# Capacity experts: the output product transposed, its blocks turned back on TensorE, the last two blocks finished singly

### Which function is being tuned?

```python
expert_input = jnp.einsum('tec,td->ecd', sec_mask, tokens)         # 8 experts, 160 slots, 128 wide
h = jax.nn.relu(jnp.einsum('ecd,edf->ecf', expert_input, w1))      # F = 512
expert_output = jnp.einsum('ecf,efd->ecd', h, w2)
out = jnp.einsum('tec,ecd->td', combine_weights, expert_output)
...
x = _layernorm(x + _L1_ffn_ref(x, ...), axis=-1)
```

### What does the change do?

The output product is transposed: the second weights stand in PE and the 160 hidden columns of the expert move, four matmuls into one bank. The bank is one of the two that the turned inputs used. ACT copies the 160 columns to memory (`c_y_t`), and PE turns each block of 128 slots back once all its experts are there, one step of the loop later. DVE then works on the turned block as before. The last two blocks, so far one pair, form a step of their own each; POOL computes their two powers first and then scatters both.

```diff
--- before.py
+++ after.py
@@ -2143,6 +2143,7 @@
         xe = sb("c_xe", [P, CH, XW], F32)
         xe_t = sb("c_xe_t", [P, SLOTS1], F32)
         hid = [sb(f"c_hid{k}", [P, FC, CAP], F32) for k in range(2)]
+        y_t = sb("c_y_t", [P, SLOTS1], F32)
         y = sb("c_y", [P, CH, D], F32)
         res = sb("c_res", [P, CH, D], F32)
         st = sb("c_st", [P, CH, 6], F32)
@@ -2155,27 +2156,19 @@
         y_ps = [bank(f"c_y_ps{k}") for k in range(2)]
         hid_ps = [ctx.enter_context(nc.psum_tensor(f"c_hid_ps{k}", [P, 2, 512], F32)) for k in range(2)]
         xe_in = m.quarter_in
-        xt_mm, xt_out, h_mm, relu_done, y_mm, y_out, steps_done, tokens_done, out_ready, out_rows = (sem(n) for n in (
-            "xt_mm", "xt_out", "h_mm", "relu_done", "y_mm", "y_out", "steps", "tokens_done", "out_ready", "out_rows"))
-        var_ready, rstd_ready, o_mm = sem("var_ready"), sem("rstd_ready"), sem("o_mm")
+        xt_mm, bank_out, h_mm, relu_done, y_mm, y_out, steps_done, tokens_done, out_ready, out_rows = (sem(n) for n in (
+            "xt_mm", "bank_out", "h_mm", "relu_done", "y_mm", "y_out", "steps", "tokens_done", "out_ready", "out_rows"))
+        var_ready, rstd_ready, yt_mm = sem("var_ready"), sem("rstd_ready"), sem("yt_mm")
         block = ctx.enter_context(nc.Block())
 
         LOADS = [(0, 2), (2, 5), (5, 8), (8, CH)]
         columns = lambda q: slice(LOADS[q][0] * P, LOADS[q][1] * P)
         loads_of = lambda e: next(q for q in range(4) if LOADS[q][1] * P >= (e + 1) * CAP)
 
-        def pieces_of(e):
-
-            found, at = [], e * CAP
-            while at < (e + 1) * CAP:
-                row = at % P
-                size = next(s for s in (P, 64, 32) if row % s == 0 and at + s <= (e + 1) * CAP)
-                found.append((at // P, row, size, at - e * CAP))
-                at += size
-            return found
-
         last_of = [(P * (c + 1) - 1) // CAP for c in range(CH)]
-        PAIRS1 = [(2 * i, 2 * i + 2) for i in range(CH // 2)]
+        TURNS = [[c for c in range(CH) if last_of[c] == e] for e in range(E1)]
+        PAIRS1 = [(0, 2), (2, 4), (4, 6), (6, 8), (8, 9), (9, CH)]
+        yt_ps = [xt_ps[k][:, 0:CAP] for k in range(2)]
 
         @block.sync
         def _(sp):
@@ -2189,13 +2182,13 @@
             def rows_t(q):
                 pe.wait_ge(xe_in[q], 32)
                 if q >= 2:
-                    pe.wait_ge(xt_out, q - 1)
+                    pe.wait_ge(bank_out, q - 1)
                 for i, c in enumerate(range(*LOADS[q])):
                     mm = nc.tensor.transpose(xt_ps[q % 2][:, i * P:(i + 1) * P], xe[:, c, 0:D], m.ident[:, :])
                 mm.then_inc(xt_mm, 1)
 
             def hidden(e):
-                pe.wait_ge(xt_out, loads_of(e) + 1)
+                pe.wait_ge(bank_out, loads_of(e) + 1)
                 if e >= 2:
                     pe.wait_ge(relu_done, e - 1)
                 for f in range(FC):
@@ -2203,22 +2196,19 @@
                                           m.e_w1[:, e, f * P:(f + 1) * P], xe_t[:, e * CAP:(e + 1) * CAP], start=True, stop=True)
                 mm.then_inc(h_mm, 1)
 
-            def output(e):
+            def output_t(e):
                 pe.wait_ge(relu_done, e + 1)
-                pieces = pieces_of(e)
-                for c, row, size, at in pieces:
-                    if row == 0 and c >= 2:
+                pe.wait_ge(bank_out, e + 3)
+                for f in range(FC):
+                    mm = nc.tensor.matmul(yt_ps[e % 2], m.e_w2[:, e, f, :], hid[e % 2][:, f, :], start=(f == 0), stop=(f == FC - 1))
+                mm.then_inc(yt_mm, 1)
+
+            def turn_output(e):
+                pe.wait_ge(bank_out, e + 5)
+                for c in TURNS[e]:
+                    if c >= 2:
                         pe.wait_ge(y_out, c - 1)
-                whole, parts = ([p for p in pieces if (p[2] == P) == full] for full in (True, False))
-                for group in (whole, parts) if pieces[0] in whole else (parts, whole):
-                    for f in range(FC):
-                        for c, row, size, at in group:
-                            mm = nc.tensor.matmul(y_ps[c % 2][row:row + size, 0:D], hid[e % 2][:, f, at:at + size],
-                                                  m.e_w2[:, e, f, :], start=(f == 0), stop=(f == FC - 1))
-                            if f == FC - 1 and row + size == P:
-                                mm.then_inc(y_mm, 1)
-                if (e + 1) * CAP % P:
-                    mm.then_inc(o_mm, 1)
+                    nc.tensor.transpose(y_ps[c % 2][:, 0:D], y_t[:, c * P:(c + 1) * P], m.ident[:, :]).then_inc(y_mm, 1)
 
             rows_t(0)
             rows_t(1)
@@ -2228,31 +2218,34 @@
                     rows_t(e + 2)
                 if e + 1 < E1:
                     hidden(e + 1)
-                output(e)
+                if e >= 1:
+                    turn_output(e - 1)
+                output_t(e)
+            turn_output(E1 - 1)
 
         @block.scalar
         def _(act):
             def rows_t(q):
                 act.wait_ge(xt_mm, q + 1)
-                nc.scalar.activation(xe_t[:, columns(q)], xt_ps[q % 2][:, 0:(LOADS[q][1] - LOADS[q][0]) * P], ACT.Copy).then_inc(xt_out, 1)
-
-            def outputs_read(e):
-
-                ends = [c for c in range(CH) if last_of[c] <= e]
-                act.wait_ge(y_mm, len(ends))
-                opened = sum(1 for x in range(e + 1) if (x + 1) * CAP % P)
-                act.wait_ge(o_mm, opened)
+                nc.scalar.activation(xe_t[:, columns(q)], xt_ps[q % 2][:, 0:(LOADS[q][1] - LOADS[q][0]) * P], ACT.Copy).then_inc(bank_out, 1)
+
+            def output_copy(e):
+                act.wait_ge(yt_mm, e + 1)
+                nc.scalar.activation(y_t[:, e * CAP:(e + 1) * CAP], yt_ps[e % 2], ACT.Copy).then_inc(bank_out, 1)
 
             rows_t(0)
             rows_t(1)
             for e in range(E1):
                 act.wait_ge(h_mm, e + 1)
                 if e >= 2:
-                    outputs_read(e - 2)
+                    act.wait_ge(yt_mm, e - 1)
                 nc.scalar.activation(hid[e % 2][:, :, :].rearrange("p (b f) n -> p b (f n)", b=2), hid_ps[e % 2][:, :, 0:2 * CAP],
                                      ACT.Relu).then_inc(relu_done, 1)
                 if e < 2:
                     rows_t(e + 2)
+                if e >= 1:
+                    output_copy(e - 1)
+            output_copy(E1 - 1)
 
         @block.vector
         def _(dve):
@@ -2276,7 +2269,7 @@
 
             def variance(i):
                 two = slice(*PAIRS1[i])
-                nc.vector.tensor_tensor(var[:, two], mv[:, two, 1], m.eps[:, 0:2], ALU.add).then_inc(var_ready, 1)
+                nc.vector.tensor_tensor(var[:, two], mv[:, two, 1], m.eps[:, 0:PAIRS1[i][1] - PAIRS1[i][0]], ALU.add).then_inc(var_ready, 1)
 
             def normalise(i):
                 dve.wait_ge(rstd_ready, i + 1)
@@ -2287,10 +2280,13 @@
 
             for q in range(4):
                 tokens(q)
-            for i in range(len(PAIRS1)):
-                finish(2 * i)
-                finish(2 * i + 1)
+            for i, blocks in enumerate(PAIRS1):
+                for c in range(*blocks):
+                    finish(c)
                 variance(i)
+                if i < len(PAIRS1) - 2:
+                    normalise(i)
+            for i in range(len(PAIRS1) - 2, len(PAIRS1)):
                 normalise(i)
 
         @block.gpsimd
@@ -2300,16 +2296,23 @@
             def inverse_deviation(i):
                 two = slice(*PAIRS1[i])
                 pool.wait_ge(var_ready, i + 1)
-                nc.gpsimd.tensor_tensor(rstd[:, two], var[:, two], m.mhalf[:, 0:2], ALU.pow).then_inc(rstd_ready, 1)
-
-            pool.wait_ge(tokens_done, 4)
-            for i in range(len(PAIRS1)):
-                inverse_deviation(i)
+                nc.gpsimd.tensor_tensor(rstd[:, two], var[:, two], m.mhalf[:, 0:PAIRS1[i][1] - PAIRS1[i][0]], ALU.pow).then_inc(rstd_ready, 1)
+
+            def scatter(i):
                 pool.wait_ge(out_ready, i + 1)
                 for c in range(*PAIRS1[i]):
                     nc.gpsimd.indirect_dma_start(out=out_flat, out_offset=bass.IndirectOffsetOnAxis(ap=to_token[:, c:c + 1], axis=0),
                                                  in_=res[:, c, :], in_offset=None, bounds_check=NT - 1,
                                                  oob_is_err=False).then_inc(out_rows, 16)
+
+            pool.wait_ge(tokens_done, 4)
+            for i in range(len(PAIRS1) - 2):
+                inverse_deviation(i)
+                scatter(i)
+            for i in range(len(PAIRS1) - 2, len(PAIRS1)):
+                inverse_deviation(i)
+            for i in range(len(PAIRS1) - 2, len(PAIRS1)):
+                scatter(i)
             pool.wait_ge(out_rows, 16 * CH)
 
 
```

### Where does the old version spend its time?

How to read it: one execution, slowest core, us unless ns; L and a number is a source line. 1 busy time by engine, 2 the same in 40 slices (tenths; PEclk the granted TensorE clock), 3 DMA queues, 4 the chain that set the end, 5 groups by cost and what they waited for, 6 DMA issues and landing times. The chain is left out here.

```text
span 1593.0 us, 37884 instructions
## 1 busy us (share of the span) xinstructions
PE 1425.0 (89%) x12249; PEld 809.1 (51%) x12249; DVE 1121.2 (70%) x2583; ACT 989.3 (62%) x2120; POOL 829.5 (52%) x1008
## 2 busy tenths in 40 slices
PE   5999999999999999999978998878888888887837
PEld 4666666666666666666645666522332332332225
DVE  5657666666667667676677777778888888888732
ACT  2656656666666666666657887637677677675711
POOL 4767767767767767767764445521231231232533
PEclk9999999999999999999979999969999999999969
DMA  6100000000000000000000000151111111111000
GB/s 191 31 22 28 22 20 26 21 20 22 25 20 24 22 20 26 21 20 27 20 12 1 0 0 14 38 144 32 44 33 49 38 33 49 30 41 32 16 24 17
DMA packets 71099, 50.82 MB, mean 32 GB/s; under 512 B 30875, under 2 KB 59408, under 8 KB 70896
## 3 DMA queue, kind: packets, MB, share of 16 engines
q1 hardware_dynamic: 67936, 45.70, 10.4%
q10 hardware_dynamic: 1760, 3.02, 0.6%
q0 software_dynamic: 1344, 1.33, 0.3%
HBM read 38.18 MB, written 13.28 MB: 32 GB/s over the span
## 5 line engine op out<-in xcount | busy, mean ns | idle before, releaser
L620 ACT ACTIVATE prob<-score_ps,nmax 128x512 f32<-128x512 f32 (+3 forms) x512 | 266.8, 528 | 148.9 <-DVE nmax L691 148.9
L691 DVE TENSOR_REDUCE nmax<-score_ps 128x1 f32<-128x512 f32 (+3 forms) x512 | 224.8, 480 | 185.2 <-PE score_ps L498 180.2
L1968 DVE TENSOR_REDUCE a_nm<-a_s 128x1 f16<-128x512 f32 x512 | 323.6, 685 | 42.9 <-PE a_s L1804 40.4
L1926 ACT ACTIVATE a_pt<-a_st 128x1024 f32<-128x1024 f32 x256 | 261.7, 1024 | 121.3 <-PE a_st L1808 120.5
L1804 PE MATMUL a_s<-a_kop,a_qop 64*128 64x512 f16 x512 | 183.9, 401 | 63.7 <-DVE a_nm L1968 56.5
L510 PE MATMUL pt_ps<-ident,prob 128*128 128x128 f32 x1280 | 182.7, 273 | 2.6 <-ACT pt L629 1.4
L629 ACT ACTIVATE pt<-pt_ps 128x512 f32<-128x512 f32 (+1 forms) x192 | 102.9, 536 | 123.7 <-PE pt_ps L510 123.7
L1808 PE MATMUL a_st<-a_qop,a_kop 64*128 64x512 f16 x512 | 174.2, 392 | 0.0
L1840 PE MATMUL a_pv<-a_pt,a_vaug 128*32 128x256 f32 x2048 | 165.9, 396 | 7.5 <-ACT a_pvs L1931 5.5
L814 POOL TENSOR_SCALAR_AFFINE_SELECT k_h<-k 64x512 f16<-64x512 f32 x130 | 80.7, 621 | 171.0 <-ACT k L653 158.5
L510 PEld LDWEIGHTS pt_ps<-ident,prob 128*128 128x128 f32 x1280 | 145.6, 141 | 35.2 <-ACT pt L629 1.6
(11 more groups left out here) (385 smaller groups left out, 3118.1 us busy)
## 6 DMA issues: line engine op xcount, KB each, us to landing
r_bc<-r_parts SPq DMA_DIRECT2D x128, 128.0 KB, 2.8
a_qop<-q_parts SPq DMA_DIRECT2D x64, 64.0 KB, 1.9
a_kop<-k_parts SPq DMA_DIRECT2D x64, 64.0 KB, 1.9
x_tok<-in_L_attn_input_dram SPq DMA_DIRECT2D x4, 512.0 KB, 13.0
r_parts<-rsum SPq DMA_DIRECT2D x128, 2.0 KB, 2.1
q_parts<-a_q_h SPq DMA_DIRECT2D x16, 128.0 KB, 2.3
k_parts<-a_k_h SPq DMA_DIRECT2D x16, 128.0 KB, 2.3
e_w<-in_L_ffn_w_dram SPq DMA_DIRECT2D x1, 2048.0 KB, 9.6
```

The lines of the kernel that those rows point to most:

```text
L620: ins = nc.scalar.activation(prob[h][:, P_OFF[c]:P_OFF[c] + w], score_ps[u][:, col:col + w], ACT.Exp, bias=nmax[h][:, c:c + 1], accum_out= ...
L691: ins = nc.vector.tensor_reduce(nmax[h][:, c:c + 1], score_ps[u][:, col:col + P * (c + 1)], AX.X, ALU.max, negate=True)
L1926: nc.scalar.activation(pt[kc % 2][r][:, :, :], st_ps[r][:, :, :], ACT.Exp, scale=1.0 / SC).then_inc(exp_done[r], 1)
L1968: nc.vector.tensor_reduce(nm[g % 2][:, c, hh:hh + 1], s_ps[j][:, :], AX.X, ALU.max, negate=True).then_inc(max_done[j], 1)
```

### How fast was the old version?

| what | us |
|---|---|
| time, median of 3 runs (1593.87 to 3457.72) | 1597.83 |
| time of the profiled execution | 1594.74 |
| span of the profiled execution | 1593.0 |
| PE busy | 1425.0 (89%) |
| DVE busy | 1121.2 (70%) |
| ACT busy | 989.3 (62%) |
| POOL busy | 829.5 (52%) |

### What was expected?

PE bounds the last 40 us before the change, GpSimd after: four pairs 17.9 us to 1579.4, the last blocks to 1584.4 against 1590.43, saving 6 us of 1593.0. Forecast 1590 us, range 1586 to 1596.

### Did it help?

New time over old: 0.9957, so close to no change.

The changed kernel takes 1590.87 us, the median of its runs (1586.87 to 1591.88), against 1597.83 us: a ratio of 0.9957, with a 95% interval of 0.9942 to 0.9973. (One run of the kernel before, of 3457.72 us, is a disturbed one and is left out of the ratio; the others took 1593.87 to 1599.25 us.) The change gains about 7 us, by the interval 4 to 9 us: small beside the whole kernel, and clear of the noise.

What follows compares the result with a forecast made beforehand.

Steps and rivals of the forecast that it cites:

- PE sets the pace before the change: In the last 40 us, PE sets the pace almost alone; old output products take 1.88 or 2.82 us, 18.8 in all.
- PE gets 6.5 to 7 us shorter: Last phase: eight output products take 10.2 us instead of 18.8, ten turns cost 2 us; PE ends near 1575, not 1582.
- ACT's copy of the transposed output hides behind the next hidden product, except for the last two: After each new output product: ACT's copy out, about 0.35 us, is hidden except for the last two.
- GpSimd becomes the limit, with 4.48 us per pair: Last phase: GpSimd needs 4.48 us from one rstd to the next, while the new PE gives a pair about every 4.3.
- The first pair comes hardly earlier, 0.6 us: Start of GpSimd's work: first rstd at about 1561.5 instead of 1562.09, as block 1 is turned one step late.
- The tail: After four pairs, to 1579.4: two rstds 1.5 us, normalise 0.35, two scatters 3.1, ending at 1584.4 against 1590.43.
- The sum, 6 us: Whole kernel: saving of 6 us of 1593.0, four tenths of a per cent, with the 2.6 us after the scatters unchanged.
- The strongest way to a slower end: At turns, PE waiting for DVE falls to half clock; its remaining 17 us nearly double, ending near 1602 us.

### Why was the prediction right, and which terms were mis-sized?

The prediction was 1590 us within 1586 to 1596 us, a small gain, and the measured time is 1590.87 us against 1597.83 us. The main cause of the measured gain is that PE's output product became cheaper: a piece of an expert cost the time of 128 moving columns however few slots stood in it, 19.5 us for the eight experts, and in the transposed form the eight take 8.7 us. How much of that reaches the end is set by GpSimd, whose turn of 4.5 us per pair of blocks becomes the limit. With the transposition alone, the last two blocks left a pair, the kernel took 1589.27 us, the same as with the full change; with the last two blocks finished singly in the old kernel and nothing else, the phase was 0.4 us shorter in its one trace. (The phase is the stretch from the first output product to the end: 38.42 us before, 30.81 us after.)

- *PE sets the pace before the change.* Right. With GpSimd's power left out of the old kernel, GpSimd still waited for each of the first four pairs, up to 6.60 us. It was not the whole truth: "almost alone" hid that GpSimd held PE up once, for 0.87 us, through DVE's late read of a block. Leaving the power out made the phase of the old kernel 3.5 us shorter, where 2.3 us were expected; 0.8 us of it is this wait.
- *PE gets 6.5 to 7 us shorter.* This term was mis-sized: PE's stretch, from its first turn of rows to its last instruction, fell from 33.75 to 23.38 us, by 10.4 us. The old products were put at 18.8 us and took 19.5 us: of the four with two pieces only the first took 1.88 us, the others 2.08 to 2.12 us. An output product of 160 columns was put at 1.28 us, by a hidden product that followed a narrow piece, and takes 1.09 us (1.5 us over eight); a turn was put at 0.2 us and takes 0.11 us in the stream (0.9 us over ten); and two gains were not seen, 0.8 us from the hidden products that are no longer behind a narrow piece and 1.1 us of waits for DVE. Three new waits at the end take 1.1 us back.
- *ACT's copy of the transposed output hides behind the next hidden product, except for the last two.* Right: PE waits for just these two copies, 0.40 us each.
- *GpSimd becomes the limit, with 4.48 us per pair.* Right, and this is why 10.4 us of PE gave 7.6 us of time. PE was expected to have a pair ready every 4.3 us, hardly faster than GpSimd's 4.48 us; it makes one in 3.7 us (a step of an expert takes 2.3 us, and a pair is 1.6 experts), so the limit is clearer than was thought. After the change its powers follow each other every 4.5 us with no wait for DVE; taking the power out of the changed kernel shortened the phase by 4.9 us (the kernel took 1584.63 us); and computing each output product twice, 8.7 us of PE work, cost only 5.0 us.
- *The first pair comes hardly earlier, 0.6 us.* It came 1.37 us earlier in relation to the first output product, again by the shorter PE products.
- *The tail: two powers of 1.5 us together, one normalise of 0.35 us, two scatters with 3.1 us.* These 4.95 us were put too high. The two powers of single blocks take 1.11 us, and from their end to the end of the last scatter it is 2.98 us, 4.09 us in all (1583.19 to 1587.28 us). The last pair took 4.51 us in the same stretch before, so the forecast's own terms made the single blocks a loss of 0.4 us; they are a gain of 0.4 us.
- *The sum, 6 us.* The phase got 7.6 us shorter, the timed runs 7.0 us between their medians. The missing 1.6 us are 0.8 us of the first pair and 0.9 us of the tail, less 0.1 us in between. That 1590 lies so near to 1590.87 us is in part luck: a saving of 6 us from the span of 1593.0 us would give 1587 us, from the median of 1597.83 us 1591.8 us, and the prediction doesn't say how it comes to 1590 us.
- *The strongest way to a slower end, PE falling to half clock at its waits for DVE.* It did not come about. In the trace after, PE's granted clock is 1.00 from 1560 us to its end at 1577.13 us, and its waits in that stretch are the two of 0.40 us for ACT's copies and one of 0.3 us for DVE. DVE did wait for GpSimd, up to 1.98 us, but PE noticed it only that once.

### What carries over to other kernels?

When an operand is cut into uneven pieces along the side that stands in PE, each piece pays for the whole moving side; let the uneven side move and the even one stand, and turn the result back if its layout matters: here ten turns of 0.11 us bought 10.8 us of products. Before counting such a gain, lay out the serial turn of the engine behind PE, here power, normalise, two scatters, 4.5 us per pair: it takes over as soon as PE is quicker, and an experiment that doubles PE's products and one that relieves that engine tell together how much of the gain it keeps. Compare two traces from an event inside the changed stage, not by their spans, when the stage comes at the end of a long kernel.

### What was not expected of the hardware?

A hidden product of eight records of 160 columns takes 1.09 us, but 1.28 us right behind a piece with 32 or 64 standing columns: 0.19 us for the change of width, in all four places where it happens before, and nowhere after. Two other places of the old kernel look alike: its fourth output product, narrow piece first, takes 2.08 us where the first, narrow piece last, takes 1.88 us, and two turns of rows behind a narrow piece take 0.37 us where they take 0.22 us after the change. The eighth output product, also narrow piece first, takes no longer than the fifth, narrow piece last, 2.12 us each, both behind a wait. The cause was not tested.

A float32 turn of 128 x 128 in the stream adds 0.11 us to the chain, as much as one of the two records of a matmul of 128 columns (117.5 ns); where PE has waited for its input it shows 0.34 us. The Trainium skill, "TensorE: Matmul & The Clock Gate", section "Part 4: PE-mode transpose", gives about 390 ns for a bf16 one alone and about 275 ns in the context of a kernel; the mean duration of a record here is 289 ns, but only 0.11 us of it is not overlapped by its neighbours, and that is what counts in a sum.

The start of the last phase moved between 1548.8 and 1556.5 us over seven traces whose work up to there is the same, which is as large as the whole effect of the change.
